# Query and output projections of a gated cross-attention kernel as three products of high and low parts

## The chip, the cores and the metric

The kernel runs on one core of a Trainium2 chip. The metric is the device time of one execution in microseconds (us); less is better. Three runs of the kernel before gave 294.46, 294.76 and 296.27 us.

The core's engines work side by side, each through its own list of instructions in order: PE (TensorE, matrix products), PEld (its weight loads), DVE (VectorE), ACT (ScalarE), POOL (GpSimd) and SP (SyncE, which here only issues DMA transfers). An engine that has to wait for a semaphore holds up everything behind that instruction on its own list. Products land in PSUM, which has eight banks.

## The reference

For 8 batches of 256 tokens with 256 features:

```
q = layernorm(x) @ Wq.T + bq;  k = ctx @ Wk.T + bk;  v = ctx @ Wv.T + bv      (16 heads of 16)
o = softmax(q k.T / sqrt(16)) v
x = x + tanh(g_xattn) * (o @ Wo.T + bo)
h = layernorm(x)
gf = global_net(mean over tokens of h)                       # 3 small layers
3 times:  tf = coupling_net(out)                             # 256-256-128-64-1, gelu, sigmoid
          out = out + (0.1 + r*(0.7*gf + 0.3*tf - 0.5)*2) * twist(out)
x = x + tanh(g_ffn) * out
```

All of it is in fp32.

## The kernel before, in words

**Stages.** Attention runs as a pipeline over the batches with five stages: A projects queries and keys, B finds the largest score of each row, C computes exponentials and their product with the values, D normalises, projects with Wo and adds the residual, E transposes the new state for the second part. Step `s` works on batch `s` in stage A, `s-1` in B, `s-2` in C, `s-3` in D and `s-4` in E. Batches 0 and 1 are projected ahead of step 1; steps 2 to 7 have a batch in stage A, steps 3 to 10 one in stage D (10 is the tail). Step 4 is the one shown below, from 82.86 to 103.40 us. After the steps comes the coupling network ("layer1" to "layer4"), and in the steps 8 and 9 and the tail its first products (`products`, L692) are mixed in.

**Slots.** A step has eight slots `j`. In each, PE computes the scores of two heads' groups for stage B (L589) and for stage C (L597), then the product with the values of the slot before (L649), and then whatever else is written for that slot. DVE takes the maxima of the stage B scores (`max_of`, L1206, two reductions a slot), ACT the exponentials (L1029). PE may not write a score bank of slot `j` before DVE has reduced the same bank of slot `j-1`. SP copies the parts of q and k from SBUF to SBUF into stacked tiles `q_st` and `k_st` (L310), and the maxima into rows of `q_st` (L346).

**Parts.** Keys and values are projected as three products of fp32r parts, `ct_hi*wkv_hi + ct_hi*wkv_lo + ct_lo*wkv_hi` (`times_kv`). The high part is a rounded copy made by ACT, the low part is what DVE gets when it subtracts it from the bank (`low_part`, L1148). Queries (`project_q`) and the output projection (`project_y`) use plain fp32 products of `x_t` and `wqo` or `wqo` and `o_nt` (`times_qo`). The results of q and k are split in the same way, `split_q`/`split_k` on ACT (L939) and `low_q`/`low_k` on DVE (L1252).

**Banks.** Three banks, `misc[0..2]` (printed as bank5 to bank7), are shared by the small uses in a fixed cyclic order, the table `USES`. Ahead of a use, PE waits for the signal of the use before it in that bank:

```
def free_bank(pe, st, use):
    m = bank_of(use)
    order = USES[m]
    i = [u[0] for u in order].index(use)
    for back in range(1, 3 * len(order)):
        name, stage, signal, per, more = order[(i - back) % len(order)]
        at = Step(st.base + (i - back) // len(order)).batch(stage)
        if at is not None:
            pe.wait_ge(signal, at.count(per, more))
            break
```

In `misc[2]` the order is `max1`, `x_t`, `q`, `max0`, `x2_t`: the transposed maxima of stage B (`max0`, `transpose_max`, L660) come right after `q`, and wait until `low_q` has read q's bank (`q_lo_done`).

Of the kernel before, what the change touches and what calls it, by code (L numbers as in the profile page):

```python
# [17 lines left out]
FP32 = mybir.dt.float32  # L18
# [75 lines left out]
def build(nc, x, ctx_in, g_xattn, g_ffn, wq, bq, wk, bk, wv, bv, wo, bo,  # L94
          w1, b1, w2, b2, w3, b3, w4, b4, gw1, gb1, gw2, gb2, gw3, gb3, arange, out):
    with ExitStack() as stack:
# [3 lines left out]
        def sem(name):  # L100
# [22 lines left out]
        wqo = sb("wqo", [P, 2, C, D])  # L123
# [28 lines left out]
        x_t = sb("x_t", [P, C, S])  # L152
# [18 lines left out]
        o_nt = sb("o_nt", [P, C, S])  # L171
# [60 lines left out]
            w_lo_done ct_lo_done bv_repeated wo_bv_ready wo_bv_added out_scaled coefficients_done w1_split""".split()  # L232
# [19 lines left out]
         fin_done, signs_done, w_lo_done, ct_lo_done, bv_repeated, wo_bv_ready, wo_bv_added, out_scaled, coefficients_done, w1_split) = [sem_of[n] for n in names]  # L252
# [45 lines left out]
        def _(sp):  # L298
# [237 lines left out]
        def _(pe):  # L536
# [25 lines left out]
            def times_kv(src, w):  # L562

                return [(s_part[:, ci, :], w_part[:, w, ci, :]) for s_part, w_part in
                        ((src[0], wkv_hi), (src[0], wkv_lo), (src[1], wkv_hi)) for ci in range(C)]

            def times_qo(src, w):
                return [(src[:, ci, :], wqo[:, w, ci, :]) for ci in range(C)]
# [196 lines left out]
            def project_q(st, a):  # L765
                pe.wait_ge(x_t_copied, a.count(1, 1))
                project(free_bank(pe, st, "q"), times_qo(x_t, 0), q_ready)

            def project_v(st, b, t):
                if b.base == 0:  # L770
                    pe.wait_ge(w_t_copied, 4)
                    pe.wait_ge(w_lo_done, 2)
# [9 lines left out]
            def project_y(st, d):  # L782
                pe.wait_ge(o_nt_copied, d.count(1, 1))
                project_rows(free_bank(pe, st, "y"), times_qo(o_nt, 1), y_ready)
# [62 lines left out]
            pe.wait_ge(w_t_copied, 2)  # L847
            project_q(Step(0), At(0))
            pe.wait_ge(w_lo_done, 1)
# [58 lines left out]
        def _(act):  # L908
# [4 lines left out]
            def copy_weight(i, psum):  # L913

                w = W_ORDER[i]
                act.wait_ge(w_tp_ready, i + 1)
                nc.scalar.copy(weight_columns(wkv_hi if w in (1, 2) else wqo, w), psum[:, :]).then_inc(w_t_copied, 1)
# [64 lines left out]
            def copy_x_t(a):  # L982
                act.wait_ge(x_tp_ready, a.count(1, 1))
                nc.scalar.copy(x_t[:, :, :].rearrange("p c s -> p (c s)"), misc[bank_of("x_t")][:, :]).then_inc(x_t_copied, 1)
# [17 lines left out]
            def copy_normed(d):  # L1002
                act.wait_ge(o_nt_ready, d.count(1, 1))
                nc.scalar.copy(o_nt[:, :, :].rearrange("p c s -> p (c s)"), misc[bank_of("o_nt")][:, :]).then_inc(o_nt_copied, 1)
# [136 lines left out]
        def _(dve):  # L1141
# [8 lines left out]
            def weight_lo(i):  # L1150
                w = W_ORDER[i]
                low_part(weight_columns(wkv_lo, w), weight_bank[i][:, :], weight_columns(wkv_hi, w), w_t_copied, i + 1, w_lo_done)
# [3 lines left out]
            def prepare_values():  # L1156

                weight_lo(2)
                dve.wait_ge(bias_in, 16 * 6)
                for ci in range(C):  # L1160
                    nc.vector.tensor_scalar(x2n[:, ci, 0:P], ones[:, :], bv_col[:, ci:ci + 1], None, ALU.mult).then_inc(bv_repeated, 1)
# [113 lines left out]

            def normalize_input(a):
# [14 lines left out]
            def step(st):  # L1291
                a, b, c, d, e = (st.batch(x) for x in STAGES)
                a = a if st.base >= 2 else None
                for j in range(8):
# [8 lines left out]
                    if j == 1 and a:  # L1303
                        split_context(a)
                    if j == 2:
                        if d:
                            norm_outputs(d, 1)
                        if st.base + 1 < B:
                            input_statistics(At(st.base + 1))
                    if j == 3 and a:  # L1310
                        low_q(a)
                    if j == 4 and a:
                        low_k(a)
                    if j == 5 and d:
                        residual_sum(d)
                    if j == 6 and d:
# [19 lines left out]
            weight_lo(0)  # L1336
            input_statistics(At(1))
# [3 lines left out]
            low_k(At(0))  # L1341
            prepare_values()
# [8 lines left out]
            norm_outputs(last, 1)  # L1351
            residual_sum(last)
# [115 lines left out]
```

## Time and profile before

| | us |
|---|---|
| runs | 294.46, 294.76, 296.27 (median 294.76) |
| the profiled execution | 293.48 |
| its span, first to last instruction | 291.6 |
| PE busy | 250.4 (86%) |
| DVE busy | 194.3 (67%) |
| ACT busy | 169.2 (58%) |
| POOL busy | 115.7 (40%) |

Busy time is the time in which at least one instruction of the engine was recorded as running. Matmuls are pipelined, so their records overlap, and what one costs in a stream is the distance between starts. The "granted clock" of PE is 1.00 at 2.4 GHz and 0.50 at 1.2 GHz. Steps 3 to 7 take 20.5 us each; the first 42.2 us are the load of the inputs, the projections of batches 0 and 1 and step 1.

### The profile page before, as it was taken

The numbers are of one execution on the slowest core, as the hardware profiler recorded it, in microseconds if no ns is written. First come the engines' busy times: TensorE is split into PE (matmuls) and PEld (weight loads), VectorE is DVE, ScalarE is ACT, GpSimd is POOL, SyncE is SP. The second block draws the span as 40 slices with busy tenths as digits, with TensorE's granted clock in tenths as the row PEclk, the third lists the DMA queues.
The fourth block names the chain that finished last, engine by engine and source line by source line (L and its number), as shares of the span: only waits on it lengthen the run. The fifth ranks groups of instructions, "written<-read, shape, count | busy, mean of one in ns | idle before, by whom it ended". The sixth has DMA issues, their size and how long they took to land.

```text
span 291.6 us, 5597 instructions
## 1 busy us (share of the span) xinstructions
PE 250.4 (86%) x1916; PEld 169.3 (58%) x1916; DVE 194.3 (67%) x478; ACT 169.2 (58%) x364; POOL 115.7 (40%) x154
## 2 busy tenths in 40 slices
PE   2683569999999999999999999969869979999950
PEld 2572456656767667667677656536446855665520
DVE  7656757889797888787877883530320329797476
ACT  2261015766586586576667775645775465666692
POOL 8800710932264064154330510480191599950000
PEclk9998557999999999999999999969999999999995
DMA  5446732422503504303204200000000000000025
GB/s 159 131 143 223 233 84 76 134 88 81 206 15 113 183 25 144 131 8 126 94 4 147 74 4 2 3 2 0 2 0 2 0 0 0 1 2 1 0 83 208
DMA packets 24604, 21.41 MB, mean 73 GB/s; under 512 B 3793, under 2 KB 24529, under 8 KB 24561
## 3 DMA queue, kind: packets, MB, share of 16 engines
q1 hardware_dynamic: 23472, 20.39, 21.0%
q10 hardware_dynamic: 576, 0.52, 0.5%
q0 software_dynamic: 528, 0.14, 0.4%
q8 instruction: 16, 0.26, 0.4%
q14 instruction: 12, 0.09, 0.1%
HBM read 5.97 MB, written 2.10 MB: 28 GB/s over the span
## 4 chain that ended last, share of the span: by engine, by line
PE 76%; SPq 7%; DVE 5%; ACT 5%; issue 3%; DMA 3%; DVEq 1%; ACTq 0%
PE bank L559 17%; PE bank L649 11%; PE bank L589 10%; PE bank L692 9%; PE bank L721 8%; PE bank L553 6%; SPq L310 5%; PE bank L597 5%; PE bank L712 3%; PE bank L670 2%; PE bank L730 2%; DMA q_st<-max_t 2%; ACT probs L1029 1%; DVE k_lo L1270 1%; DVE x L1387 1%
## 5 line engine op out<-in xcount | busy, mean ns | idle before, releaser
L1206 DVE TENSOR_REDUCE neg_max<-bank 128x2 f32<-128x512 f32 x128 | 82.2, 684 | 30.7 <-PE bank L589 30.7
L1029 ACT ACTIVATE probs<-bank 128x512 f32<-128x512 f32 x128 | 69.9, 603 | 23.0 <-PE bank L597 22.9
L589 PE MATMUL bank<-k_st,q_st 63*128 63x256 f32 x256 | 49.1, 328 | 12.1 <-DVE neg_max L1206 8.1
L589 PEld LDWEIGHTS bank<-k_st,q_st 63*128 63x128 f32 x256 | 34.9, 201 | 28.1 <-issue 16.0
L597 PE MATMUL bank<-q_st,k_st 64*128 64x256 f32 x256 | 47.3, 316 | 2.2 <-ACT probs L1029 2.2
L649 PE MATMUL bank<-probs,v_sl 128*32 128x256 f32 x512 | 41.8, 398 | 0.6 <-ACT probs L1029 0.6
L597 PEld LDWEIGHTS bank<-q_st,k_st 64*128 64x128 f32 x256 | 33.4, 191 | 5.6 <-issue 3.0
L449 POOL TENSOR_TENSOR var_eps<-mean_var_all,eps 128x2 f32<-128x2 f32 x8 | 1.6, 196 | 85.5 <-DVE mean_var_all L1247 85.5
L721 PE MATMUL bank<-v_sl,w_sb 128*128 128x512 f32 x48 | 23.7, 616 | 1.9 <-ACT v_sl L947 1.4
L449 POOL TENSOR_TENSOR var_eps<-mean_var,eps 128x2 f32<-128x2 f32 x8 | 1.6, 195 | 49.8 <-DVE mean_var L1230 49.7
L495 POOL TENSOR_SCALAR xr<-x,mean_var_all,rstd_all 128x256 f32<-128x256 f32 x16 | 21.2, 1329 | 0.0
L1236 DVE SCALAR_TENSOR_TENSOR x<-bank,tanh_g,x_b 128x512 f32<-128x512 f32 x8 | 6.0, 744 | 19.3 <-PE bank L559 19.3
L486 POOL TENSOR_SCALAR x2n<-x,mean_var_all,rstd_all 128x256 f32<-128x256 f32 x14 | 17.1, 1227 | 0.7
L500 POOL TENSOR_SCALAR tw<-xr 128x128 f32<-128x128 f32 x32 | 16.5, 538 | 0.7
L559 PE MATMUL bank<-x_t,wqo 128*128 128x256 f32 x64 | 16.6, 404 | 0.0
L954 ACT ACTIVATE probs<-bank,b_sb 128x512 f32<-128x512 f32 x12 | 8.3, 689 | 13.4 <-PE bank L721 13.4
L649 PEld LDWEIGHTS bank<-probs,v_sl 128*32 128x32 f32 x512 | 10.2, 109 | 9.7 <-ACT probs L1029 1.1
L947 ACT ACTIVATE v_sl<-bank,b_sb 128x512 f32<-128x512 f32 x24 | 15.2, 685 | 0.8 <-PE bank L712 0.7
L559 PE MATMUL bank<-wqo,o_nt 128*128 128x256 f32 x64 | 15.2, 381 | 0.0
L464 POOL TENSOR_SCALAR xn<-x_in,mean_var,rstd 128x256 f32<-128x256 f32 x12 | 14.6, 1226 | 0.6
L721 PEld LDWEIGHTS bank<-v_sl,w_sb 128*128 128x128 f32 x48 | 8.1, 189 | 11.4 <-issue 6.7
L559 PEld LDWEIGHTS bank<-x_t,wqo 128*128 128x128 f32 x64 | 12.1, 199 | 4.2 <-issue 2.8
(188 smaller groups left out, 509.7 us busy)
## 6 DMA issues: line engine op xcount, KB each, us to landing
q_st<-q_hi SPq DMA_DIRECT2D x32, 128.0 KB, 2.1
k_st<-k_hi SPq DMA_DIRECT2D x32, 128.0 KB, 2.1
x_in<-in_x_dram SPq DMA_DIRECT2D x8, 256.0 KB, 2.9
c_in<-in_ctx_dram SPq DMA_DIRECT2D x8, 256.0 KB, 3.2
q_st<-q_lo SPq DMA_DIRECT2D x16, 128.0 KB, 2.1
k_st<-k_lo SPq DMA_DIRECT2D x16, 128.0 KB, 2.1
out_dram<-x SPq DMA_DIRECT2D x8, 256.0 KB, 2.2
q_st<-max_t SPq DMA_DIRECT2D x32, 8.0 KB
```

The lines of the kernel that those rows point to most:

```text
L486: last = nc.gpsimd.tensor_scalar(x2n[:, t, :], x2[:, d.n(), t, :], mean_all[:, d.n(), t:t + 1], rstd_all[:, d.n(), t:t + 1], ALU.subtract, ...
L495: last = nc.gpsimd.tensor_scalar(xr[:, b, t, :], x2[:, b, t, :], mean_all[:, b, t:t + 1], rstd_all[:, b, t:t + 1], ALU.subtract, ALU.mult)
L500: last = nc.gpsimd.tensor_scalar(tw[:, b, :, to * Q:(to + 1) * Q], xr[:, b, :, of * Q:(of + 1) * Q], factor, None, ALU.mult)
L553: last = nc.tensor.transpose(psum[:, c * S + t * P:c * S + (t + 1) * P], src[:, t, c * P:(c + 1) * P], ident[:, :])
L559: last = nc.tensor.matmul(psum, lhs_t, rhs, start=(i == 0), stop=(i == len(pairs) - 1))
L589: return nc.tensor.matmul(s1_bank[i][:, t * S:(t + 1) * S], q_st[b.ring][rows, j, t * P:(t + 1) * P], k_st[b.ring][rows, j, :], start=True ...
L597: return nc.tensor.matmul(st_bank[e][:, i * S:(i + 1) * S], k_st[c.ring][rows, 2 * g + i, t * P:(t + 1) * P], q_st[c.ring][rows, 2 * g + i ...
L649: last = nc.tensor.matmul(pv_bank[SLOT * i:SLOT * (i + 1), g % 2 * S:(g % 2 + 1) * S], v_sl[:, c.u, t, 4 * g + i, :], probs[:, j % 2, 2 * ...
L692: last = nc.tensor.matmul(uv_psum(n)[:, :], x_part[p % 2][ci][:, k // TC, k % TC * P:(k % TC + 1) * P], w_part[:, ci, :], start=(i == 0), ...
L721: last = nc.tensor.matmul(l2_bank[:, :], w2_sb[:, ci, :], h1[n % 2][:, ci, :], start=(ci == 0), stop=(ci == C - 1))
L1029: nc.scalar.activation(probs[:, j % 2, 2 * e_row:2 * e_row + 2, :].rearrange("p i s -> p (i s)"), st_bank[e_row][:, :], ACT.Exp, scale=DK ...
L1206: nc.vector.tensor_reduce(neg_max[:, j // 4, i, j % 4, :], s1_bank[i][:, :].rearrange("p (t s) -> p t s", t=TC), AX.X, ALU.max, negate=Tru ...
```

## The change

Wq and Wo get a high and a low part as well, and so do the transposed input (`xt_hi`, `xt_lo`) and the transposed attention output (`ot_hi`, `ot_lo`). DVE makes the low parts in two new subtractions per batch, `split_input` in slot 2 and `split_normed` in slot 4, and two more at the start for the weights. The small product for the output bias stays fp32 and runs over both parts of Wo. In a step, keys are projected in slot 2 and queries in slot 3 (before: queries in 2, keys in 3), `low_k` moves to slot 3 and `low_q` to slot 4, SP stacks keys ahead of queries, the output projection moves from slot 4 to 5, the first half of the values from 5 to 4, and the residual sum and its statistics from slots 5 and 6 to 6 and 7.

```diff
-        wqo = sb("wqo", [P, 2, C, D])
+        wqo_hi, wqo_lo = (sb(f"wqo_{part}", [P, 2, C, D], F32R) for part in ("hi", "lo"))
...
-            [("o_a", "D", o_normed, 2, 1), ("o_b", "D", o_normed, 2, 2), ("o_nt", "D", o_nt_copied, 1, 1), ("y", "D", x2_done, 1, 1)],
+            [("o_a", "D", o_normed, 2, 1), ("o_b", "D", o_normed, 2, 2), ("o_nt", "D", ot_lo_done, 1, 1), ("y", "D", x2_done, 1, 1)],
             [("c_t", "A", ct_lo_done, 1, 1), ("k", "A", k_lo_done, 2, 2), ("v", "B", v_done, 1, 1)],
-            [("max1", "C", max_t_copied, 2, 2), ("x_t", "A", x_t_copied, 1, 1), ("q", "A", q_lo_done, 2, 2),
+            [("max1", "C", max_t_copied, 2, 2), ("x_t", "A", xt_lo_done, 1, 1), ("q", "A", q_lo_done, 2, 2),
              ("max0", "B", max_t_copied, 2, 1), ("x2_t", "E", state_ready, 2, 2)],
...
@@ SP, step
+                    stack_keys(a, range(C))
                     stack_queries(a, range(C))
-                    stack_keys(a, range(C))
...
@@ PE
             def times_qo(src, w):
-                return [(src[:, ci, :], wqo[:, w, ci, :]) for ci in range(C)]
+                return times_parts(src, (wqo_hi, wqo_lo), w)
...
             def output_bias():
                 pe.wait_ge(bv_repeated, C)
-                pe.wait_ge(w_t_copied, 4)
-                product(misc[0][:, 0:D], [(x2n[:, ci, 0:P], wqo[:, 1, ci, :]) for ci in range(C)]
+                pe.wait_ge(w_lo_done, 4)
+                product(misc[0][:, 0:D], [(x2n[:, ci, 0:P], part[:, 1, ci, :].bitcast(FP32))
+                                          for part in (wqo_hi, wqo_lo) for ci in range(C)]
                         ).then_inc(wo_bv_ready, 1)
...
             def project_q(st, a):
-                pe.wait_ge(x_t_copied, a.count(1, 1))
-                project(free_bank(pe, st, "q"), times_qo(x_t, 0), q_ready)
+                pe.wait_ge(xt_lo_done, a.count(1, 1))
+                project(free_bank(pe, st, "q"), times_qo((xt_hi, xt_lo), 0), q_ready)
...
                     if j == 2 and a:
-                        project_q(st, a)
+                        project_k(st, a)
                     if j == 3:
                         if d:
                             transpose_normed(st, d)
                         if a:
-                            project_k(st, a)
-                    if j == 4:
-                        if b:
-                            transpose_max(st, b, 0, "max0")
-                        if d:
-                            project_y(st, d)
-                    if j == 5 and b:
+                            project_q(st, a)
+                    if j == 4 and b:
+                        transpose_max(st, b, 0, "max0")
                         project_v(st, b, 0)
+                    if j == 5 and d:
+                        project_y(st, d)
...
@@ ACT, step
                     if j == 2 and a:
-                        split_q(a)
+                        split_k(a)
                     if j == 3:
                         if d:
                             copy_normed(d)
                         if a:
-                            split_k(a)
+                            split_q(a)
...
@@ DVE, step
+                    if j == 2 and a:
+                        split_input(a)
...
                     if j == 3 and a:
-                        low_q(a)
-                    if j == 4 and a:
                         low_k(a)
-                    if j == 5 and d:
+                    if j == 4:
+                        if d:
+                            split_normed(d)
+                        if a:
+                            low_q(a)
+                    if j == 6 and d:
                         residual_sum(d)
-                    if j == 6 and d:
+                    if j == 7 and d:
                         output_statistics(d)
```

How the lists of the engines stand, at the places that the prediction speaks of. PE in step 4, slot 4, before (bank4 takes the product with the values, bank7 is `misc[2]`, bank5 `misc[0]`):

```order
L649 MATMUL bank4<-probs,v_sl 32x256 [waits exp_done]
L649 MATMUL bank4<-probs,v_sl 32x256 x3
L660 MATMUL bank7<-ident,max_parts 32x128 [waits q_lo_done,max_parts_done]
L559 MATMUL bank5<-wqo,o_nt 128x256 [waits o_nt_copied]
L559 MATMUL bank5<-wqo,o_nt 128x256 x3
```

Here the output projection stands between the transposed maxima and the scores of slot 5. PE in the change, the end of slot 3 in the same step:

```order
L553 MATMUL bank5<-ident,o_n 128x128 [waits o_normed]
L553 MATMUL bank5<-ident,o_n 128x128 x3
L559 MATMUL bank7<-xt_hi,wqo_hi 128x256 [waits xt_lo_done]
L559 MATMUL bank7<-xt_hi,wqo_hi 128x256
L559 MATMUL bank7<-xt_hi,wqo_lo 128x256 x2
L559 MATMUL bank7<-xt_lo,wqo_hi 128x256 x2
```

Four products of `x_t`, which stood in slot 2, have become twelve in three kinds behind the transposes of slot 3 (a second half repeats the last four rows). PE in the change, slot 4, behind its scores:

```order
L652 MATMUL bank4<-probs,v_sl 32x256 [waits exp_done]
L652 MATMUL bank4<-probs,v_sl 32x256 x3
L663 MATMUL bank7<-ident,max_parts 32x128 [waits q_lo_done,max_parts_done]
L559 MATMUL bank6<-wkv_hi,ct_hi 128x256 [waits k_lo_done]
L559 MATMUL bank6<-wkv_hi,ct_hi 128x256
L559 MATMUL bank6<-wkv_lo,ct_hi 128x256 x2
L559 MATMUL bank6<-wkv_hi,ct_lo 128x256 x2
```

The transpose that waits for `q_lo_done` has stayed where it was; the values' first half follows it in place of the output projection.

DVE in step 4, from the reductions of slot 3 to those of slot 5, before:

```order
L1206 TENSOR_REDUCE neg_max<-bank 128x2 [waits s1_ready] x2
L1252 SCALAR_TENSOR_TENSOR q_lo<-bank,bqk,q_hi 128x256 [waits q_hi_done]
L1252 SCALAR_TENSOR_TENSOR q_lo<-bank,bqk,q_hi 128x256
L1217 CAST max_parts<-neg_max 128x16 [waits s1_maxed,max_tp_ready]
L1219 TENSOR_TENSOR max_parts<-neg_max,max_parts 128x16
L1206 TENSOR_REDUCE neg_max<-bank 128x2 [waits s1_ready] x2
L1252 SCALAR_TENSOR_TENSOR k_lo<-bank,bqk,k_hi 128x256 [waits k_hi_done]
L1252 SCALAR_TENSOR_TENSOR k_lo<-bank,bqk,k_hi 128x256
```

The same place of the change:

```order
L1209 TENSOR_REDUCE neg_max<-bank 128x2 [waits s1_ready] x2
L1255 SCALAR_TENSOR_TENSOR k_lo<-bank,bqk,k_hi 128x256 [waits k_hi_done]
L1255 SCALAR_TENSOR_TENSOR k_lo<-bank,bqk,k_hi 128x256
L1220 CAST max_parts<-neg_max 128x16 [waits s1_maxed,max_tp_ready]
L1222 TENSOR_TENSOR max_parts<-neg_max,max_parts 128x16
L1209 TENSOR_REDUCE neg_max<-bank 128x2 [waits s1_ready] x2
L1149 TENSOR_TENSOR ot_lo<-bank,ot_hi 128x512 [waits o_nt_copied]
L1255 SCALAR_TENSOR_TENSOR q_lo<-bank,bqk,q_hi 128x256 [waits q_hi_done]
L1255 SCALAR_TENSOR_TENSOR q_lo<-bank,bqk,q_hi 128x256
```

`q_lo` stood ahead of the two reductions of slot 4 and now stands behind them and behind the new `ot_lo`.

## Rows read from the trace of the kernel before

**Rows 1.** The page, part 1: busy time, share of the span, instructions.

```profile
PE 250.4 (86%) x1916; PEld 169.3 (58%) x1916; DVE 194.3 (67%) x478; ACT 169.2 (58%) x364; POOL 115.7 (40%) x154
```

**Rows 2.** Busy time by stretch, step 4: length, then each engine, clock, DMA.

```profile
83.40:103.90 20.50, 20.32 (x196) 14.07 (x196) 17.07 (x43) 13.98 (x31) 8.50 (x11) 1.00 0.31 106
```

**Rows 3.** Timeline of PE, step 4, slots 4 and 5: start, length, line.

```profile
94.05 0.38 PE L589 MATMUL bank<-k_st,q_st 63*128 63x256 f32 x1
...
95.30 0.28 PE L660 MATMUL bank<-ident,max_parts 128*32 128x128 f32 x1
95.42 1.89 PE L559 MATMUL bank<-wqo,o_nt 128*128 128x256 f32 x8
...
99.38 0.38 PE L589 MATMUL bank<-k_st,q_st 63*128 63x256 f32 x1
```

**Rows 4.** Timeline of DVE, step 4.

```profile
87.21 0.68 DVE L1148 TENSOR_TENSOR ct_lo<-bank,ct_hi 128x512 fp32r<-128x512 f32 x1
...
94.59 1.29 DVE L1206 TENSOR_REDUCE neg_max<-bank 128x2 f32<-128x512 f32 x2 [0.77 <-PE bank L589]
95.80 0.87 DVE L1252 SCALAR_TENSOR_TENSOR k_lo<-bank,bqk,k_hi 128x256 fp32r<-128x256 f32 x2
```

**Rows 5.** Chain of waits: start, share of the chain, what; projections.

```profile
52.26 1.62 PE bank L559 x12
...
68.81 1.93 PE bank L559 x8
...
75.43 1.73 PE bank L559 x8
...
98.55 0.90 PE bank L559 x6
...
162.92 0.71 PE bank L559 x6
```

**Rows 6.** Groups by form: weight loads of the key projections' kind, mean ns last.

```profile
L559 PEld LDWEIGHTS bank<-ct_hi,wkv_hi 128*128 128x128 f32 x32 | 5.0, 189 | 0.8 <-issue 0.4 <-DVE ct_lo L1148 0.3
```

**Rows 7.** Timeline of PE, end of step 2.

```profile
61.22 1.13 PE L559 MATMUL bank<-wqo,x2n 128*128 128x256 f32 x4
62.86 0.35 PE L589 MATMUL bank<-k_st,q_st 63*128 63x256 f32 x1 [0.51 <-issue]
```

**Rows 8.** Timeline of PE, step 8, slot 4.

```profile
176.75 0.28 PE L660 MATMUL bank<-ident,max_parts 128*32 128x128 f32 x1
```

**Rows 9.** Timeline of ACT, step 8, slot 4.

```profile
177.53 0.26 ACT L996 CAST max_t<-bank 32x128 fp32r<-32x128 f32 x1
```

**Rows 10.** Timeline of PE, step 9, slots 6 and 7.

```profile
209.84 0.50 PE L597 MATMUL bank<-q_st,k_st 64*128 64x256 f32 x4 [0.70 <-ACT probs L1029]
...
211.85 0.50 PE L597 MATMUL bank<-q_st,k_st 64*128 64x256 f32 x4 [0.94 <-ACT probs L1029]
```

**Rows 11.** Timeline of ACT, start of the program.

```profile
11.21 0.59 ACT L984 COPY x_t<-bank 128x512 f32<-128x512 f32 x1 [3.34 <-PE bank L553]
```

**Rows 12.** Chain of waits, start of the program.

```profile
12.03 2.67 PE bank L559 x8
...
15.65 0.62 SPq L310
...
37.35 4.79 DMA q_st<-max_t
```

**Rows 13.** Timeline of PE: two of its longer waits.

```profile
191.89 0.39 PE L660 MATMUL bank<-ident,max_parts 128*32 128x128 f32 x1 [2.21 <-DVE max_parts L1219]
...
217.86 1.99 PE L721 MATMUL bank<-v_sl,w_sb 128*128 128x512 f32 x4 [1.39 <-ACT v_sl L947]
```

**Rows 14.** Busy time by stretch around the first of these waits.

```profile
189.60:191.00 1.40, 0.08 (x1) 0.00 (x0) 1.40 (x3) 1.40 (x4) 1.40 (x3) 1.00 0.00 0
191.00:193.00 2.00, 1.11 (x4) 0.92 (x5) 1.35 (x4) 0.34 (x2) 2.00 (x3) 0.50 0.00 0
...
195.00:197.80 2.80, 2.80 (x18) 1.77 (x19) 0.10 (x1) 1.60 (x3) 1.09 (x3) 0.50 0.00 0
```

More of the change, by code:

```diff
@@ L151, in build @@
         xn = sb("xn", [P, TC, D])
-        x_t = sb("x_t", [P, C, S])
+        xt_hi, xt_lo = (sb(f"xt_{part}", [P, C, S], F32R) for part in ("hi", "lo"))
         stats = sb("stats", [P, TC, 6])
@@ L170, in build @@
         x2n = sb("x2n", [P, TC, D])
-        o_nt = sb("o_nt", [P, C, S])
+        ot_hi, ot_lo = (sb(f"ot_{part}", [P, C, S], F32R) for part in ("hi", "lo"))
         rden = sb("rden", [P, TC, 2, 4])
@@ L251, in build @@
          x_hi_done, x_parts_done, uv_ready, uv_done, mixed_done, xr_done, tw_done, gl_ready, gl_done, base_done,
[L252 removed]
+         fin_done, signs_done, w_lo_done, ct_lo_done, bv_repeated, wo_bv_ready, wo_bv_added, out_scaled, coefficients_done, w1_split, xt_lo_done, ot_lo_done) = [sem_of[n] for n in names]
         USES = [
[L257 removed]
+            [("o_a", "D", o_normed, 2, 1), ("o_b", "D", o_normed, 2, 2), ("o_nt", "D", ot_lo_done, 1, 1), ("y", "D", x2_done, 1, 1)],
             [("c_t", "A", ct_lo_done, 1, 1), ("k", "A", k_lo_done, 2, 2), ("v", "B", v_done, 1, 1)],
[L259 removed]
+            [("max1", "C", max_t_copied, 2, 2), ("x_t", "A", xt_lo_done, 1, 1), ("q", "A", q_lo_done, 2, 2),
              ("max0", "B", max_t_copied, 2, 1), ("x2_t", "E", state_ready, 2, 2)],
@@ L560, in product, with times_parts @@
                 return last
+            def times_parts(src, weights, w):
+                return [(s_part[:, ci, :], w_part[:, w, ci, :]) for s_part, w_part in
+                        ((src[0], weights[0]), (src[0], weights[1]), (src[1], weights[0])) for ci in range(C)]
             def times_kv(src, w):
-                return [(s_part[:, ci, :], w_part[:, w, ci, :]) for s_part, w_part in
-                        ((src[0], wkv_hi), (src[0], wkv_lo), (src[1], wkv_hi)) for ci in range(C)]
+                return times_parts(src, (wkv_hi, wkv_lo), w)
             def times_qo(src, w):
-                return [(src[:, ci, :], wqo[:, w, ci, :]) for ci in range(C)]
+                return times_parts(src, (wqo_hi, wqo_lo), w)
             def project(psum, pairs, ready):
@@ L782, in project_y @@
             def project_y(st, d):
-                pe.wait_ge(o_nt_copied, d.count(1, 1))
-                project_rows(free_bank(pe, st, "y"), times_qo(o_nt, 1), y_ready)
+                pe.wait_ge(ot_lo_done, d.count(1, 1))
+                project_rows(free_bank(pe, st, "y"), times_qo((ot_hi, ot_lo), 1), y_ready)
             def transpose_state(st, e):
@@ L847, in _ @@
             pe.wait_ge(w_t_copied, 2)
+            pe.wait_ge(w_lo_done, 2)
             project_q(Step(0), At(0))
-            pe.wait_ge(w_lo_done, 1)
             project_k(Step(0), At(0))
@@ L916, in copy_weight @@
                 act.wait_ge(w_tp_ready, i + 1)
-                nc.scalar.copy(weight_columns(wkv_hi if w in (1, 2) else wqo, w), psum[:, :]).then_inc(w_t_copied, 1)
+                nc.scalar.copy(weight_columns(wkv_hi if w in (1, 2) else wqo_hi, w), psum[:, :]).then_inc(w_t_copied, 1)
             def split_hi(p):
@@ L983, in copy_x_t @@
                 act.wait_ge(x_tp_ready, a.count(1, 1))
-                nc.scalar.copy(x_t[:, :, :].rearrange("p c s -> p (c s)"), misc[bank_of("x_t")][:, :]).then_inc(x_t_copied, 1)
+                nc.scalar.copy(xt_hi[:, :, :].rearrange("p c s -> p (c s)"), misc[bank_of("x_t")][:, :]).then_inc(x_t_copied, 1)
             def split_q(a):
@@ L1003, in copy_normed @@
                 act.wait_ge(o_nt_ready, d.count(1, 1))
-                nc.scalar.copy(o_nt[:, :, :].rearrange("p c s -> p (c s)"), misc[bank_of("o_nt")][:, :]).then_inc(o_nt_copied, 1)
+                nc.scalar.copy(ot_hi[:, :, :].rearrange("p c s -> p (c s)"), misc[bank_of("o_nt")][:, :]).then_inc(o_nt_copied, 1)
             def copy_values(b):
@@ L1151, in weight_lo @@
                 w = W_ORDER[i]
-                low_part(weight_columns(wkv_lo, w), weight_bank[i][:, :], weight_columns(wkv_hi, w), w_t_copied, i + 1, w_lo_done)
+                hi, lo = (wkv_hi, wkv_lo) if w in (1, 2) else (wqo_hi, wqo_lo)
+                low_part(weight_columns(lo, w), weight_bank[i][:, :], weight_columns(hi, w), w_t_copied, i + 1, w_lo_done)
             flat = lambda x: x.rearrange("p c s -> p (c s)")
@@ L1158, in prepare_values @@
                 weight_lo(2)
+                weight_lo(3)
                 dve.wait_ge(bias_in, 16 * 6)
@@ L1274, in split_context, with split_input, split_normed @@
                 low_part(flat(ct_lo[:, a.u, :, :]), misc[bank_of("c_t")][:, :], flat(ct_hi[:, a.u, :, :]), ct_hi_done, a.count(1, 1), ct_lo_done)
+            def split_input(a):
+                low_part(flat(xt_lo[:, :, :]), misc[bank_of("x_t")][:, :], flat(xt_hi[:, :, :]), x_t_copied, a.count(1, 1), xt_lo_done)
+            def split_normed(d):
+                low_part(flat(ot_lo[:, :, :]), misc[bank_of("o_nt")][:, :], flat(ot_hi[:, :, :]), o_nt_copied, d.count(1, 1), ot_lo_done)
             def normalize_input(a):
@@ L1336, in _ @@
             weight_lo(0)
+            weight_lo(1)
+            split_input(At(0))
             input_statistics(At(1))
@@ L1341, in _ @@
             low_k(At(0))
+            split_input(At(1))
             prepare_values()
@@ L1351, in _ @@
             norm_outputs(last, 1)
+            split_normed(last)
             residual_sum(last)
```

5 lines of the change are left out of this document (2 added, 3 removed).

## The prediction

> **What bounds the kernel now.** I read the totals first: PE is busy 250.4 of 291.6 us, DVE 194.3 [rows 1]. That average hides stages, so I then read the busy time by stretch. In step 4, which stands for the steps 3 to 7, PE is busy 20.32 of 20.50 us at the full granted clock and DVE 17.07 [rows 2]: PE's list is the step, and DVE has some 3.4 us to spare. The chain of waits agrees; it runs through PE in these steps, and shows what a projection costs there: 1.93 us for eight records of fp32 products behind the values' product, 1.73 behind a transpose, against 1.62 for the twelve fp32r products of the key projection in the first of these places [rows 5]. The first 42 us are set otherwise: the chain goes from the first query projection to SP's transfers at 15.65 and on through them to a landing that ends at 42.1 [rows 12].
>
> **Query projection.** In slot 2 twelve fp32r products (the keys) take the place of eight fp32 records: 1.62 for 1.93, so -0.31 a step [rows 5]. In slot 3 twelve take the place of twelve: 0.
>
> The row shows weight loads of 189 ns each [rows 6], so twelve of them last 2.27 us, longer than the 1.62 in which twelve products with their loads are through; loads run beside products. The Trainium skill ("TensorE: Matmul & The Clock Gate", Part 3: Packing small matmuls) says that a load overlaps running products only where the row groups differ, and ours use all rows. By that rule a projection would cost loads and products one after the other, 2.27 + 1.42 = 3.7 us, and the sixteen would add some 28 us. The measured 1.62 is against it, and decides.
>
> **Output projection and values.** The output projection goes from behind the transposed maxima (1.73) to behind the values' product (1.62), the first half of v from 0.90 there to between 0.71 and 0.90 behind the transpose [rows 5]: -0.2 together, against the 5.33 us that the slots 4 and 5 take [rows 3].
>
> **New work on DVE.** Two subtractions like ct_lo, 0.68 each [rows 4], are 1.36 a step. By the total they fit: 17.07 + 1.36 = 18.4 of the 20.0 that PE would need. `split_input` in slot 2 is done ahead of the query projection in slot 3; `split_normed` in slot 4 ahead of the output projection in slot 5. Their cover is DVE's idle time; without it they would cost their length.
>
> **The wait that moves.** This is the term that decides. The transposed maxima (L660) share bank7 with q and wait for `q_lo_done`. Before, q_lo was made in slot 3, ahead of slot 4's reductions, and PE came to the transpose 1.25 us after the slot's start without waiting (94.05 to 95.30) [rows 3]. Now q_lo stands behind slot 4's two reductions, which themselves need PE's scores of slot 4, and behind ot_lo. From the slot's start: the reductions begin after 0.54 (94.05 to 94.59) and hold DVE 1.21 (to 95.80); ot_lo takes 0.68, about 0.6 as the next starts before its end; the two halves of q_lo 0.87, as k_lo does [rows 3, 4]. That is 3.2 us, and PE is there after 1.25: a wait of **2.0 us**. Behind it on PE stand v and all later slots; DVE, ACT and SP get their next work from these. It recurs in the steps 3 to 7: 2.0 - 0.31 - 0.2 = +1.5 each, **+7.5**.
>
> **Step 2** has no stage D, so no ot_lo: 0.54 + 1.21 + 0.87 - 1.25 = 1.4 of wait, less 0.4 of gains. The output bias goes from four fp32 records in 1.13 us to eight, +1.0; 0.5 of idle behind it [rows 7], a landing that came last, is covered. **+1.5**.
>
> **Step 8** has no q, but there v waits until ACT has copied the transposed maxima. The copy ends at 177.79 [rows 9], and v now follows the transpose, which starts at 176.75 and takes 0.1 of PE's stream [rows 8]: 0.9 of wait, 0.2 of gains, **+0.7**. Before, the output projection lay between.
>
> **Step 9**: PE waits 0.70 and 0.94 for exponentials in the slots 6 and 7 [rows 10]. The projection moves from ahead of slot 5's scores to behind them, so ACT starts up to 1.93 sooner and the projection fills these waits. Ends 0 and -1.9; I take the sum of the waits, **-1.6**. The residual comes later for POOL, whose result PE needs after another chain through ACT: nothing. **Tail**: twelve for eight, **-0.3**; its new subtraction lies beside the coupling layers.
>
> **Start.** The query projection now waits for xt_lo: x_t's copy ends at 11.80 [rows 11], plus 0.68 gives 12.5 in place of 12.03 [rows 12]. The projection itself took 2.67 there against 1.93 later, so it ran partly slower; twelve products take between 1.42 and twice that. Everything behind it is SP's chain, so a shift comes out at the end: between -0.8 and +1.5, taken **+0.5**, nearest the later start. The weights' low parts lie beside it; batch 1's lie within SP's chain.
>
> **SP** stacks six transfers of k ahead of those of q. q_lo's two leave SP about 3.2 + 1.3 after slot 4's start, the maxima behind them; the next step then starts over 11 us after that slot. Nothing.
>
> Sum: 0.5 + 1.5 + 7.5 + 0.7 - 1.6 - 0.3 = +8.3, on the profiled execution's 293.48: **301.8**. (That execution lies 1.3 below the median of the runs, so the runs may come out a little higher.)
>
> **The clock.** A wait of PE can cost more than itself. At 191.89 PE had waited 2.21 us; the granted clock was 1.00 before 191.0 and 0.50 from there to 197.8, so 6.8 us at 1.2 GHz, worth at most 3.4. A wait of 1.39 us at 216.5 was followed by no fall [rows 13, 14]. My five waits of 2.0 are nearer to 2.21, but stand between dense work [rows 2], which the 2.21 did not. Between none (0) and all five (+17) I take one: +3.4, **305**.
>
> The Trainium skill (the same page, Loop structure matters more than you think) has a long wait between bursts of matmuls let the clock fall each time; by it all five would, and the time would be 319. The trace bears it out for the 2.21 and not for the 1.39.
>
> **Rivals.**
> - *The wait without a fall of the clock*: 301.8, from 299.5 to 303.5 with the start's and step 9's ends. For it: step 4's PE is dense around the wait. 33%.
> - *Each wait brings a fall*: 312 to 319. For it: 2.0 is near 2.21. Against it: the wait of 1.39, and that the fall at 191.0 came in a thin step. 8%.
> - *q_lo is there in time, faster than before*: then only the gains are left, 0.5 - 5 x 0.5 + 0.7 - 1.6 - 0.3 = -3.2, or 290. It holds if DVE is through q_lo within 1.25 us of slot 4's start; the two reductions alone end after 1.75. 4%.
> - *DVE becomes late*: split_input's 0.6 in slot 2 pushes the reductions of slot 3 and 4, and the wait grows from 2.0 to 2.6: +3.0, or 304.8 without a fall. For it: slot 2 already holds most of DVE's small work. Against: 3.4 us of idle a step. 8%.
>
> The forecast, the wait with one to three falls (303 to 312), has 47%. About 1% can be told from no change here. Under 1% of change needs the wait to be mostly filled; I give that 4%, faster 4%, slower 92%. The range 299.5 to 312 leaves out the fourth and fifth fall, the faster rival and part of the ends.
>
> **What would show it.** Right: PE idle before L663 of about 2 us, put down to q_lo, in the steps 3 to 7 and 1.4 in step 2, and steps of 22 us; the query and output projections with twelve records in 1.4 to 1.6 us; DVE idle in slot 5, as it waits for PE. Each fall shows as a stretch at 0.50 behind such a wait. Wrong: L663 without idle time, steps of 20.0 us, or PE waiting mainly for reductions or for xt_lo.

## The result and the profile after

The changed kernel takes **309.3 us** (median of four runs, 306.76 to 309.77) against 295.51 for the kernel before on the same chip: ratio 1.045, 95% interval 1.037 to 1.052. All ratios count only executions within 1.5% of the fastest of their kernel. Its profiled execution took 309.77 with a span of 307.84; that of before 293.48 with 291.55, so the traces account for 16.29 us. The medians lie only 13.79 apart: the traced execution of before is 2.0 under its median, that of the changed kernel 0.5 above.

The page of the changed kernel, span, busy time and granted clock in 40 slices:

```profile
span 307.8 us, 5751 instructions
...
PE 253.7 (82%) x1984; PEld 174.8 (57%) x1984; DVE 203.7 (66%) x496; ACT 170.0 (55%) x364; POOL 116.1 (38%) x154
...
PEclk9998557889989999899899989999999999999995
```

Beside [rows 1], PE is busy 3.3 us longer and the span is 16.3 longer, so most of the loss is waiting; DVE's share is no larger. The 8s in the clock's line at the slices 8, 9, 12, 17, 20 and 24 are new. What PE waits for in the steps 3 to 7 (us in total, times, longest):

```profile
PE bank L663 <- DVE q_lo L1255: 10.2, 5, 2.0
```

Busy time by stretch, step 4 (22.19 us), step 5 (23.47), and a piece of step 5; the columns are those of [rows 2], the granted clock is the third number from the right:

```profile
91.32:113.51 22.19, 19.98 (x202) 14.26 (x203) 18.00 (x45) 13.64 (x29) 8.13 (x10) 1.00 0.29 98
113.51:136.98 23.47, 21.24 (x202) 15.07 (x203) 17.71 (x41) 14.20 (x33) 8.08 (x10) 0.93 0.28 93
...
128.15:131.56 3.41, 3.41 (x22) 2.15 (x22) 1.29 (x2) 1.25 (x3) 0.00 (x0) 0.50 0.55 192
```

Step 4 has the wait alone, and is 1.7 longer than in [rows 2]. Step 5 has the same wait, and then 3.41 us at half clock, which begin 0.4 us behind it (timeline of PE; the wait stands in brackets):

```profile
127.76 0.27 PE L663 MATMUL bank<-ident,max_parts 128*32 128x128 f32 x1 [2.05 <-DVE q_lo L1255]
```

There are five such stretches, of 3.41 us each, in the steps 2, 3, 5, 6 and 7. The stretch at 191 of before [rows 14] has no counterpart: all of step 9 ran at full clock. Step by step (a step begins with its first score product):

| Part | Predicted | Measured, after less before |
|---|---|---|
| start, to step 2 | +0.5 | 42.24 to 45.04: +2.80 |
| step 2 | +1.5 | 20.63 to 22.66: +2.03, one fall |
| steps 3 to 7 | +7.5 | 102.18 to 116.25: +14.07, four falls; step 4, without one, +1.65 |
| step 8 | +0.7 | 22.97 to 24.23: +1.26 |
| step 9 | -1.6 | 29.84 to 25.87: -3.97 |
| tail | -0.3 | 73.69 to 73.79: +0.10 |
| falls of the clock | +3.4 | in the rows above |
| sum | +11.7 | +16.29 |

The start in the chain of waits, beside [rows 12]:

```profile
12.78 5.47 PE bank L559 x24
18.27 0.85 ACT k_hi L940 x2
19.19 0.53 SPq L310
...
35.09 2.42 SPq L305
...
40.68 4.27 DMA q_st<-max_t
```

Twenty-four products, the query and the key projection of batch 0, follow one another at half speed, 0.21 us from start to start, where the same products stand 0.12 apart later. The trace's record of the full clock begins at 18.92, not 13.51; ahead of it the clock column shows 1.00 for want of a record. SP goes on at 19.19, where before it went on at 17.66, and then one load of context is issued 1.9 us slower than the same one before (2.42 for 0.50).

### The profile page after: what moved, and what is told of

It is laid out like the page before. It is cut to its first block, busy times and chain, and to the rows that moved or that the text cites. A ratio compares the mean times of both kernels' runs of the same rounds, so it can differ in the third digit from the quotient of the medians.

```text
span 307.8 us, 5751 instructions
## 1 busy us (share of the span) xinstructions
PE 253.7 (82%) x1984; PEld 174.8 (57%) x1984; DVE 203.7 (66%) x496; ACT 170.0 (55%) x364; POOL 116.1 (38%) x154
## 4 chain that ended last, share of the span: by engine, by line
PE 66%; DVE 16%; SPq 6%; ACT 3%; issue 3%; DMA 2%; DVEq 2%; POOL 1%; ACTq 0%; POOLq 0%
PE bank L559 16%; PE bank L592 9%; PE bank L652 9%; PE bank L695 8%; PE bank L724 7%; PE bank L553 6%; DVE neg_max L1209 5%; SPq L310 4%; PE bank L600 3%; PE bank L715 3%; PE bank L733 2%; PE bank L673 2%; DVE q_lo L1255 2%; DMA q_st<-max_t 1%; DVE xn L1290 1%
## 5 line engine op out<-in xcount | busy, mean ns | idle before, releaser
L592 PE MATMUL bank<-k_st,q_st 63*128 63x256 f32 x256 | 51.7, 339 | 12.8 <-DVE neg_max L1209 8.8
L592 PEld LDWEIGHTS bank<-k_st,q_st 63*128 63x128 f32 x256 | 36.6, 209 | 27.8 <-issue 11.8
L600 PE MATMUL bank<-q_st,k_st 64*128 64x256 f32 x256 | 49.5, 325 | 2.0 <-ACT probs L1030 2.0
L652 PE MATMUL bank<-probs,v_sl 128*32 128x256 f32 x512 | 43.7, 415 | 0.6 <-ACT probs L1030 0.6
L600 PEld LDWEIGHTS bank<-q_st,k_st 64*128 64x128 f32 x256 | 34.9, 198 | 4.9 <-issue 2.4
L663 PE MATMUL bank<-ident,max_parts 128*32 128x128 f32 x16 | 4.6, 290 | 13.1 <-DVE q_lo L1255 11.8
L474 POOL TENSOR_TENSOR x_b<-x_in,bo_bc 128x256 f32<-128x256 f32 x16 | 12.1, 776 | 6.2 <-DVE bo_bc L1172 6.2
L997 ACT CAST max_t<-bank 32x128 fp32r<-32x128 f32 x16 | 4.1, 254 | 17.1 <-PE bank L663 17.1
L940 ACT ACTIVATE k_hi<-bank,bqk 128x256 fp32r<-128x256 f32 x16 | 6.7, 471 | 10.9 <-PE bank L559 10.9
```

Source lines behind the costliest of these rows:

```text
L592: return nc.tensor.matmul(s1_bank[i][:, t * S:(t + 1) * S], q_st[b.ring][rows, j, t * P:(t + 1) * P], k_st[b.ring][rows, j, :], start=True ...
L600: return nc.tensor.matmul(st_bank[e][:, i * S:(i + 1) * S], k_st[c.ring][rows, 2 * g + i, t * P:(t + 1) * P], q_st[c.ring][rows, 2 * g + i ...
L652: last = nc.tensor.matmul(pv_bank[SLOT * i:SLOT * (i + 1), g % 2 * S:(g % 2 + 1) * S], v_sl[:, c.u, t, 4 * g + i, :], probs[:, j % 2, 2 * ...
```

## Experiments

Theory: in slot 4, PE stands 2.05 us at the transposed maxima (max0) for q_lo; this, and the clock's fall behind it, is the loss. Rival: the added products or DVE's added operations set the step. The ratio is always to the kernel before on the same chip.

**1. max0 in slot 5.**

```diff
                     if j == 4 and b:
-                        transpose_max(st, b, 0, "max0")
+                        if b.base == B - 1:
+                            transpose_max(st, b, 0, "max0")
                         project_v(st, b, 0)
-                    if j == 5 and d:
-                        project_y(st, d)
+                    if j == 5:
+                        if d:
+                            project_y(st, d)
+                        if b and b.base < B - 1:
+                            transpose_max(st, b, 0, "max0")
```

ScalarE's copy_max moves with it.

> From the changed kernel. TensorE's transpose max0 and ScalarE's copy of it stand in slot 5 behind the output projection, in steps 1 to 7; in step 8 they stay in slot 4, since the values' first half waits for that copy there. All products, low parts and VectorE's order stay. Theory (the queries' low part reaches the bank late, TensorE stands 2.0 us at max0, and the clock falls behind that wait): the wait at max0 is gone or below 0.3 us, steps 3 to 7 take 20.0 to 20.5 us each (22.2 to 23.6 in the changed kernel), no stretch at half clock in steps 3 to 7, and the time is about 293 us (290 to 297); the fall at 191 us of the kernel before may come back, +3. Rival 1 (the eighteen more products a step or VectorE's three more operations set the step): the steps stay above 22 us and the time above 305. Rival 2 (the late copy of max0 becomes the new wait, at the store of the maxima ahead of the next step): the wait at max0 goes, steps end about 1 us later than 20, 298 to 302 us.

Measured: 292.59 us, ratio 0.994 (0.991 to 0.998): all of the loss is gone. The steps 3 to 7 take 19.84 to 20.28. Step 4 in the windows, and max0 in the timeline, now behind the output projection and without a wait:

```profile
86.77:106.67 19.90, 19.72 (x203) 14.19 (x204) 17.62 (x45) 13.46 (x28) 8.13 (x10) 1.00 0.33 110
```

```profile
102.44 0.27 PE L663 MATMUL bank<-ident,max_parts 128*32 128x128 f32 x1
```

The same products, the same low parts, the same DVE: the rival falls. From 51.0 to 283 the only fall is one of 3.41 us at 194.4. Of the late store, PE waits once 0.6 us.

**2. q_lo ahead of ot_lo.**

```diff
                     if j == 4:
-                        if d:
-                            split_normed(d)
                         if a:
                             low_q(a)
+                        if d:
+                            split_normed(d)
```

> From the changed kernel. VectorE makes the queries' low part ahead of the normed outputs' low part in slot 4; nothing else moves. Theory: the wait at max0 shrinks by that one operation, 0.65 us, to 1.4 us in steps 3 to 7, so 3.2 us less for five steps. If the clock falls still come behind 1.4 us, about 306 us; if they stay away there, as behind the wait of 1.39 us in the kernel before, some 6 us less again, about 300. Rival (the wait at max0 isn't what the steps are longer by): no change, 309.

Measured: 298.16, ratio 1.014 (1.008 to 1.020). The five waits, in total:

```profile
PE bank L663 <- DVE q_lo L1255: 7.2, 5, 1.5
```

0.6 less each, as worked out, and no stretch at half clock from 48.3 to 287. The lower of the two prices came: with 0.6 us off the wait no fall follows it. Step 2's wait, still 1.61, brought none in this execution either.

**3. The wait filled with work.**

```diff
                     if j == 4 and b:
+                        if a:
+                            bank_v = free_bank(pe, st, "v")
+                            for _ in range(12):
+                                nc.tensor.matmul(bank_v[:, 0:D], ct_hi[:, b.u, 0, 0:P], wkv_hi[:, 1, 0, :],
+                                                 start=True, stop=True)
                         transpose_max(st, b, 0, "max0")
```

> From the changed kernel. Twelve products on parts that lie ready are added on TensorE ahead of max0 in slot 4 of steps 2 to 7, into the bank that the values overwrite right behind them, so TensorE works through most of the wait instead of standing idle; the result is the same. Theory (an idle wait of 1.6 to 2.05 us makes the clock fall for 3.41 us, which costs 1.4 us more): the wait left at max0 is about 0.4 us, each step is still 22.2 us, but steps 2, 3, 5, 6 and 7 lose their stretches at half clock: 5 times 1.4, about 302.5 us. Rival 1 (the falls come from something other than the idle wait): falls stay, 309 or more. Rival 2 (only the length of the wait counts and the products come on top): 315.

Measured: 301.76, ratio 1.025 (1.018 to 1.031). Timeline of PE in step 4, and the windows of the steps 5 and 6:

```profile
99.67 1.67 PE L831 MATMUL bank<-wkv_hi,ct_hi 128*128 128x256 f32 x12
101.79 0.27 PE L663 MATMUL bank<-ident,max_parts 128*32 128x128 f32 x1 [0.45 <-DVE q_lo L1260]
```

```profile
109.57:131.57 22.00, 21.38 (x214) 15.65 (x215) 17.71 (x41) 14.19 (x33) 8.08 (x10) 1.00 0.29 99
131.57:153.59 22.02, 21.40 (x215) 15.68 (x216) 17.72 (x41) 14.20 (x33) 8.08 (x10) 1.00 0.22 75
```

max0 starts as late as before, PE does more work, and the steps are 1.46 shorter than 23.47. So it is PE's standing idle that brings the fall, and a fall costs 1.46 here beside the wait. Of the 8.4 us between the two traces 6.6 lie in the steps 2 to 7; 1.8 lie in the start, which the filling doesn't touch. The Trainium skill ("TensorE: Matmul & The Clock Gate", HAM oscillation — how this bites in real kernels) counts half of the throttled time as its price. By it 3.41 us would cost 1.7, an estimate, and the 1.46 stands near it.

**4. The order alone**, in the kernel before: keys ahead of queries on PE, ACT, DVE and SP; fp32 products stay.

```diff
                     if j == 2 and a:
-                        project_q(st, a)
+                        project_k(st, a)
...
                         if a:
-                            project_k(st, a)
+                            project_q(st, a)
```

> From the kernel before. Only the order is changed: keys are projected ahead of queries, on all engines (products, copies, low parts, stacking transfers). Products stay in fp32, output projection, values and residual stay where they were. Theory (it is the order that brings the wait, since max0 shares the queries' bank): TensorE waits at max0 for the queries' low part 1.3 to 1.5 us in six steps, +8 us, and 0 to 5 falls of 1.4 us behind it: 303 to 310 us. Rival (the split into parts with its operations on VectorE is what costs): no change from the kernel before, 295.

Measured: 303.09, ratio 1.031 (1.022 to 1.041).

```profile
PE bank L660 <- DVE q_lo L1252: 8.7, 6, 1.4
```

The order by itself brings the wait, without ot_lo 1.4 us long, and in these six no fall. Only one execution is traced: two of the other three have a mean granted clock of 0.935 and 0.936, against 0.945 in the traced one, and take 3.0 and 3.5 us more, so falls behind waits of 1.4 aren't ruled out there.

**5. The order undone**, in the changed kernel: queries first again, values in slot 5 behind the output projection, parts kept (the reverse of the diff above, on all four engines).

> From the changed kernel. The order of the kernel before is restored (queries ahead of keys on all engines) and the values' first half goes back to slot 5, behind the output projection; the three-part products, all low parts and the output projection in slot 5 stay. Theory (the order brings the wait, not the products): no wait for a low part in slot 4, steps 3 to 7 take 19.8 to 20.3 us with no half-clock stretch, 0.3 us a step less than in the kernel before because the queries' and outputs' products are shorter; the start stays that of the changed kernel, 2 us later than before: about 292 us (289 to 296). Rival (eighteen more products and three more operations on VectorE set the step): steps above 22 us, above 305.

Measured: **299.10**, ratio 1.017 (1.010 to 1.023). My number missed by 7. No wait is left in slot 4, but slot 2 has a new one (timeline of PE, step 4):

```profile
94.15 0.48 PE L559 MATMUL bank<-xt_hi,wqo_hi 128*128 128x256 f32 x2 [1.26 <-DVE xt_lo L1151]
```

The query projection is the next thing on PE after x_t's low part; five times 1.26 is 6.3 us. I had not costed it. So the new order in the change does work: with the keys in slot 2, the input's low part has a slot to be made in. That order moves the wait to q_lo, unless max0 goes a slot later too. No stretch at half clock came behind the waits of 1.26.

**6. As 5, values back in slot 4.**

```diff
                         transpose_max(st, b, 0, "max0")
+                        project_v(st, b, 0)
                     if j == 5:
                         if d:
                             project_y(st, d)
-                        if b:
-                            project_v(st, b, 0)
```

> As the run before, but the values' first half stays in slot 4 as in the changed kernel. It writes the bank that the keys are projected into, and now the keys' low part is the late one. Theory (whoever uses the bank of the last low part in slot 4 waits): max0 no longer waits, but the values' first product waits 2.0 us for the keys' low part, in steps 3 to 7 alike; steps of 22.2 us, or 23.5 with a half-clock stretch behind it, 303 to 309 us. Rival (only max0 and the queries' bank are at fault): no wait, 292 us as in the run before.

Measured: 314.80, ratio 1.068 (1.061 to 1.076). What PE waits for in the steps 3 to 7:

```profile
PE bank L559 <- DVE k_lo L1255: 8.7, 5, 1.7
PE bank L559 <- DVE xt_lo L1149: 6.3, 5, 1.3
```

As the theory has it, the wait goes to whoever uses the late low part's bank; on top comes the 1.26 of run 5, hence more than 309. Behind two of the five waits of 1.74 the clock fell (steps of 24.65 and 24.86 for 23.2).

**7. Start: context, keys and their transfers first** (on 1).

```diff
-            transpose_x(Step(0), At(0))
             transpose_context(Step(0), At(0))
-            pe.wait_ge(w_t_copied, 2)
-            pe.wait_ge(w_lo_done, 2)
-            project_q(Step(0), At(0))
+            transpose_x(Step(0), At(0))
+            pe.wait_ge(w_lo_done, 1)
             project_k(Step(0), At(0))
+            pe.wait_ge(w_lo_done, 2)
+            project_q(Step(0), At(0))
```

Likewise for batch 1, and on ACT, DVE and SP.

> From the kernel with max0 in slot 5. Only the prologue: context transposed ahead of x, keys of the first two batches projected, split and stacked ahead of queries, VectorE's low parts in that order. Theory (in the changed kernel the first stacking transfers wait for a queries' projection that waits for two weights' and the input's low parts): the first stacking transfer is issued near 15 us instead of 16.6, step 1 begins at 22.5 to 23.5 us instead of 24.3 to 26.3, and the time is 290.5 us (288.5 to 292.5). Rival (the transfers behind it, or the late rise of the clock, set when step 2 begins, so an earlier projection gains nothing): 292.6, no change.

Measured: 289.95 (three executions; with the fourth, which the ratio doesn't count, 290.94), ratio 0.986 (0.977 to 0.994); the interval overlaps that of run 1, so no gain is shown. The start is read from the next run, which has the same one.

**8. Both ends** (on 7): in step 8 v0 behind the output projection; in step 9 the output statistics ahead of the state's low part.

```diff
-                    if j == 6 and d:
-                        residual_sum(d)
-                    if j == 7 and d:
+                    if j == 6 and d:
+                        residual_sum(d)
+                        if st.base == LAST:
+                            output_statistics(d)
+                    if j == 7 and d and st.base < LAST:
                         output_statistics(d)
```

> The run before, and two more edits: in step 8 the values' first half goes behind the output projection, so it no longer waits for ScalarE's copy of the last maxima; in step 9 VectorE makes the output statistics ahead of the state's low part. Theory: step 8 is 0.8 us shorter (24.2 to 23.4) and TensorE's wait for GpSimd's x2n at the tail's first transposes falls from 1.35 to about 0.4 us: 1.7 us less than the run before, 289 us (287 to 291). Rival (the tail is bound by VectorE's chain behind these, and step 8 by the exponentials): within 0.5 us of the run before.

Measured: 291.61, ratio 0.989 (0.983 to 0.996). Step 8 takes 23.19 for 24.23, and PE's wait for x2n ahead of the tail is 0.81 for 1.35, with a new one of 0.35 for v_sl behind it; between the medians nothing is resolved. The start did not come forward; the first stacking transfer went out at 17.01, not near 15, because the input's normalization on DVE lasted 4.98 us (3.48 in the changed kernel), which I can't explain. The chain ahead of step 2:

```profile
38.98 0.55 SPq L346
...
39.58 4.62 DMA q_st<-max_t
...
44.29 0.55 PE bank L592
```

**9. Parameters' loads on ScalarE** (on 8).

```diff
-            load_params()
...
+            load_params()
             run_steps(step)
```

> The run before (both ends), and the five loads of parameters that SyncE's queue issues between the stacking transfers and the first store of maxima (2.9 us there) are issued by ScalarE, which is idle at that point. Theory (the start is SyncE's chain of transfers, each issued some 0.62 us after the last, so that a late first stacking transfer moves all of them): the first store of maxima is issued near 36 us instead of 39.0, step 2 begins at 42 to 42.5 us instead of 44.3, where VectorE's reductions of step 1 end, and the time is 2 us less, 289.5 (287.5 to 290.5). Rival (step 2 waits for the reductions anyway): no change, 291.5.

Measured: **288.98**, ratio 0.981 (0.975 to 0.987), which just overlaps run 8's. Transfers of SP, and the chain:

```profile
37.68 8.44 SPq L346 DMA_DIRECT2D q_st<-max_t  x3
```

```profile
41.66 0.69 DVE neg_max L1218
...
42.49 0.55 PE bank L584
```

Five transfers fewer on SP, and step 2 begins 1.8 earlier, now at the end of step 1's reductions: SP's chain did set the start of run 8. Of the 1.8, 0.75 was there when step 1 began, which the edit doesn't explain; the first store of maxima went out at 37.68, not near 36.

**10. Step 1 filled** (on 9): six products into an unused bank in each of the slots 1 to 7, results never read.

```diff
                     scores(b, c, j)
+                    if st.base == 1 and j > 0:
+                        for _ in range(6):
+                            nc.tensor.matmul(misc[0][:, 0:D], ct_hi[:, b.u, 0, 0:P], wkv_hi[:, 1, 0, :], start=True, stop=True)
```

> The run before, and six products on parts that lie ready are added on TensorE in each of slots 1 to 7 of step 1, into a bank that nothing uses there, so TensorE works where it waited for the reductions. Theory (the long stretch at half clock from 28 to 48 us comes from TensorE's idle waits in step 1): the stretch is gone or shorter, step 2's first slots run at full clock and step 1's slots are shorter too: 1 to 2 us less than the run before, 288. Rival 1 (the products delay the scores that the reductions wait for): 1 to 3 us more. Rival 2 (the stretch has another cause): it stays, no change.

Measured: **287.88**, ratio 0.979 (0.973 to 0.984), the fastest; against run 9 the intervals overlap. The stretch at half clock, in run 9 and then here:

```profile
26.55:47.02 20.47, 13.44 (x70) 9.47 (x70) 13.83 (x33) 3.79 (x8) 6.78 (x10) 0.50 0.54 165
```

```profile
28.53:31.94 3.41, 3.38 (x16) 2.83 (x15) 2.46 (x5) 0.00 (x0) 0.00 (x0) 0.50 1.11 335
31.94:47.00 15.06, 13.31 (x115) 9.82 (x113) 12.39 (x31) 4.69 (x11) 6.83 (x10) 1.00 0.40 118
```

The steps 1 and 2 take 17.49 and 19.06 for 18.77 and 20.81. So PE's idle waits brought most of the stretch. But in this execution the 3.0 is given back: step 4 began with a wait for the stored maxima, and the clock fell at 83.14 behind it, so that the steps 3 and 4 took 21.11 and 22.07 for 20.11 and 19.85. That the filling pays here isn't shown.

```profile
82.31 0.35 PE L584 MATMUL bank<-k_st,q_st 63*128 63x256 f32 x1 [1.63 <-DMA q_st<-max_t]
```

**11. The kernel before with the parameters' loads on ScalarE** (the diff of 9 alone).

> From the kernel before: only the five loads of parameters are issued by ScalarE. Theory (SyncE's chain sets the start there too): step 2 begins 1.5 to 2 us earlier, at 40.3 to 40.7 us instead of 42.2, and the time is 292 us (291 to 293). Rival: no change, 293.8. Against it stands the run of both ends with the same edit: the difference of the two is what the new products and order are worth once the waits they brought are out, by the theory 2 to 4 us.

Measured: 291.55, ratio 0.992 (0.989 to 0.996). But step 2 began at 41.87, not 40.3 to 40.7: only 0.4 earlier than in the kernel before, as the reductions of step 1 then set it. So it isn't shown that the start brought the 292: against the trace of before, 2.6 us are gained in step 9, where no fall followed, and 1.5 are lost in the tail, where one did. Against run 9 it is 2.6 slower: the change is a gain of about 1% once max0, the start's order and the ends are put right. Of it 1.6 us lie in the steps 3 to 7 (102.2 to 100.6); whether the kernel before would gain by the new start and ends too was not tried.

## Why the prediction held where it did

**The wait that moves: right in place and size.** 2.0 us at L663, put down to q_lo, in the steps 3 to 7: measured 2.05 five times. Runs 1, 2 and 4 show its three parts: the shared bank, ot_lo's 0.6, the order's 1.4. Step 4 took 22.19, the 22 foretold. Without falls (run 3) the steps 2 to 7 are 9.5 longer than before; 9.0 was predicted. In step 2 the wait was 1.61 for 1.4.

**Projections: right.** The query projection lasts 1.59 us and the output projection 1.60, with twelve records each; against the rule on weight loads that was weighed there the measured time decided rightly.

**The clock: the step that failed most.** "Between none (0) and all five (+17) I take one: +3.4." Four of the five waits of 2.05 were followed by a fall, and so was step 2's 1.61, though not the same wait in run 2. Both factors were wrong, in opposite directions: the price came from a stretch of 6.8 us [rows 14], and these are 3.41 long and cost 1.46 (0.6 in step 2), together 6.6. The forecast had one to three falls, and the range by its own words left out the fourth and fifth; five came, and the time lies in it because each was cheap. That is luck, and so is that the misses of the start (+2.3) and of step 9 (-2.4) cancel. The rival "each wait brings a fall" had 8%, and its mechanism is nearly what came; at the measured price it gives about 309, not 312 to 319. The density of the work around the wait, which I held against it, didn't protect. The Trainium skill ("TensorE: Matmul & The Clock Gate", Loop structure matters more than you think) has the clock fall behind a long wait of PE, 8 us in its example. The prediction stretched this to waits of 2.0; the trace agrees for four of five waits of 2.05, and for none of the eleven of 1.4 in runs 2 and 4. The length of the wait doesn't decide alone: in step 9 a wait of 2.2 came with a fall in the kernel before and in run 4, not in run 11. What else does, and why step 4 was spared, stays open.

**Start: missed**, +2.8 for +0.5, above the end of +1.5. I let the query projection run slower, and not the key projection behind it; the clock rose 5.4 us later, and both ran at half speed. That gives 1.5 in SP's chain. The rest is the slow load at 35.09. Runs 1, 2, 3, 5 and 6 have the same start: there step 2 began at 42.81 to 45.58, +0.6 to +3.3, each time behind one slow load here or right behind, of 1.11 to 1.84 us. The kernel before and the runs 4 and 8 have none, but run 11, with the old products and order, has one of 1.20, so it isn't shown to belong to the change; its cause is open.

**Step 8**: the slots 4 and 5 grew by 0.73 (0.7 predicted), with 0.80 of wait for the copy. The other 0.5 is in the slots 1 and 2, and was not foreseen; 0.3 of it is PE's wait for the state's low part, 0.72 where it was 0.41.

**Step 9: the sum hid a wrong reason.** The two waits for exponentials were to be filled [rows 10]; they stand at the slots 5 and 7 now (0.75 and 0.69), and the slots 4 to 7 gained 0.46. PE's wait for max_parts shrank from 2.21 [rows 13] to 1.26, and the fall behind it did not come. Run 11, the old order without that fall, takes 27.28 in step 9: so 2.6 of the 3.97 is the fall, which other executions of the new order have (27.34 in run 1). The 1.4 that is left is near the 1.6 foretold, but 0.95 of it is the wait for max_parts, which the prediction did not name. POOL's later residual, put at nothing, shows ahead of the tail. PE waits for x2n there, in place of the 1.39 that [rows 13] shows for v_sl:

```profile
233.12 0.66 PE L553 MATMUL bank<-ident,x2n 128*128 128x128 f32 x4 [1.35 <-POOL x2n L486]
```

It took the place of a wait as long; run 9 has it at 0.81, and step 9 takes 25.87 there too. So "nothing" was right for the time.

**Tail: the -0.3 came, and 0.4 was lost behind it.** PE's last product comes 0.30 earlier after the start of the tail than before. DVE then stood idle for 0.45 us ahead of `out_scale`, 0.08 in the kernel before, in both for nothing that the trace shows.

## What to carry to other kernels

When a product is split into parts, the time of the products is the small term: list each new low part and put a slot between it and its first user, and one between the last low part and whoever takes its bank next. Moving the order only moves the wait (runs 4, 5 and 6); moving the waiting transpose behind work that lies ready removed it (run 1). Price a new idle wait of PE with the clock in mind, as a range in the number of falls and in their length: one stretch in the old trace, here of 6.8 us, gave neither.

## What the runs showed of the hardware

- Behind idle waits of PE of 2.05 us in dense work the granted clock fell in four cases of five; behind 1.74 in two of five, behind 1.63 in one (run 10), behind 1.61 in one of two (step 2 of the changed kernel, not of run 2), behind 1.4 in none of eleven, behind 1.26 in none of ten (steps 3 to 7 of runs 5 and 6). Such a stretch lasted 3.41 us. These are counts of single traces and no threshold: in step 9, whose work is thin, the clock fell behind a wait of 1.26 in runs 1 and 8.
- Products whose results nobody reads, put into an idle wait, took away all five falls, 6.6 us in the steps 2 to 7 (run 3).
- SP's stacking transfers are issued one after another, some 0.6 us each. Five loads of parameters moved off SP brought step 2 forward by 1.8 us in run 9, of which about 1.1 came behind the start of step 1, and by 0.4 in run 11.
